# Value tables kept in SBUF and stacked on 64 rows, in a metaformer kernel on eight cores

## The chip, the cores and the metric

One Trainium2 chip, eight cores, one launch. All cores run the same program on their own share of the work. The metric is the device time of the slowest core in microseconds (us).

## What is computed

The reference is a network of two "metaformer" layers over x of shape (2, 32, 128, 128). The change lies in the first one's attention block; the part that matters, shortened:

```python
xa_n = _inorm(xa, norm_g[0], norm_b[0])              # xa: 64 images of 128x128
k = _fno_layer(xa_n, wK, wKs, bKs, (64, 64))         # 32 heads, 16x16 modes a corner
q = _fno_layer(xa_n, wQ, wQs, bQs, (64, 64))
v = _fno_layer(xa_n, wV, wVs, bVs, (128, 128))
scores = einsum('bhtd,bhsd->bhts', q, k) / sqrt(64 * 64)
attn_w = softmax(scores, axis=-1)                    # 32 images attend to 32 images, per head
out = einsum('bhts,bhsd->bhtd', attn_w, v)
projd = _fno_layer(out, wP, wPs, bPs, (128, 128))    # 32x32 modes, sums over the heads
attention = _inorm(projd + xa, norm_g[1], norm_b[1])
```

An `_fno_layer` multiplies the low modes of the two-dimensional spectrum by complex weights and adds a pointwise skip. Two mixer layers of the same kind, a spectral filter over the tokens (STU), a resampling convolution and a layer of experts (top 2 of 8) follow and are not touched.

## The kernel before, in words

Cores 0 to 3 hold the first batch entry, 4 to 7 the second. Each core owns 8 of its 32 images in the later stages, but computes the attention block for all 32 (NI = 32), since every image attends to every other. The program is a row of stages; each is a block with one instruction list per engine (sync, gpsimd, vector, scalar, tensor), ordered among each other by semaphores and closed by a barrier. The order within a list is written by hand. The first three stages are the ones that the diff touches.

**Spectrum stage** (L309 to 518). SP loads x in four parts and then the constants and weights. VectorE takes the statistics of the rows, normalises the rows of 24 images (`norm_rows`, L411 to 415; GpSimd does the last 8, L386 to 389), and then goes through eight slots of four images. In each slot `norm_in` (L424 to 432) writes the normalised images into `xn`, which has two slots; SP stores them to HBM (`xn_d`, L366 to 368), and a slot of `xn` is written again only when its store has landed. TensorE does the transform along rows (L500), ScalarE copies the result out of PSUM (L477), TensorE does the columns and a downsampled image (L508 to 511), VectorE copies the spectra (`s_xf`, L440) and their low modes (`s_xl`, L442, L443), and computes one of eight parts of the score weights (`att.weights.prepare`, the helper's line is L552). After the slots come the special rows of the score weights, the taps of a later filter, and the copy of the gram matrix. TensorE ends with the gram matrix of the downsampled images, 128 small products (L515 to 518), as soon as ScalarE has copied those images. GpSimd joins filter matrices (`mats.join`, L1897 and L1911) meanwhile. SP at last moves the low modes within SBUF into the three operands of the scores (L372 to 376), stores the spectra to HBM (`xf_d`, L377) and finishes the filter tables.

**Attention stage** (L702 to 840). SP loads the operands of the value tables (`ValueTables.load`, L266: weights of V and of the projection, 1 MB and 512 KB); GpSimd multiplies them into one table per head (`run`, L273 to 295), with three operations of ScalarE between (`skips`, L297); SP stores the table to HBM (`d_d`, L304). VectorE forms the products of spectra and weights for eight groups of modes, two of 128x1024 each (`kp` and `kq`, L770 to 774); `kq` has four slots in the buffer of x. TensorE sums them into scores (L828). Nine small operations (L777 to 783) and the softmax follow. SP issues, in this order: operands of the tables, two table stores, images (after all scores are done with x), half of the spectra, the tables back from HBM with heads on partitions (L663), and the other half of the spectra. ScalarE rounds the tables to fp32r (`split_high`, L679) and GpSimd takes the remainder (`split_low`, L683), which ends the stage.

**Mixing stage** (L843 to 1008). Sixteen steps n, two halves of the modes by eight groups of heads. TensorE fills two pairs of PSUM banks a step with the table, spread from heads to (head, image) rows by a product with `pick`, the high and the low part summed there: four products of 32 rows a pair (L963 to 972). VectorE multiplies a pair by the spectra in three products (L926, L927, L931), ScalarE copies one pair to SBUF (L942) and GpSimd does the fourth product from the copy (L912). TensorE sums the four over heads and images with the softmax weights (L974 to 982). In the first eight steps TensorE also does a skip product of the images (L1006), ScalarE copies it out (L945) and, after every fourth, issues four stores of it (L950); the next skip product waits for that copy, as it uses the same PSUM bank. ScalarE rounds the filter matrices (`mats.high`) before step 2, GpSimd splits them after steps 3 and 6, and SP fetches the next ones when that is done.

## Time and profile before

| | |
|---|---|
| three runs | 832.89, 833.01, 834.24 us; median 833.01 |
| profiled execution | 835.56 us; span 833.8 us on its slowest core (5) |
| spans of the eight cores | 813.9 to 833.8 us |
| mean granted clock of TensorE, by core | 0.782 to 0.822 |
| busy share, core 5 | PE 72%, DVE 61%, PE weight loads 52%, ACT 44%, POOL 23% |
| spectrum stage, core 5 | from 0 to 111.89 us |
| attention stage, core 5 | from 111.89 to 158.30 us |
| mixing stage, core 5 | from 158.30; its last copy ends at 251.57 us |

The granted clock is the share of full speed that the throttle allowed TensorE. The times of the page and of the trace are of one profiled execution, on its slowest core unless another is named; they start at the span's first instruction. PE is TensorE's matmul, PEld its weight load, DVE VectorE, ACT ScalarE, POOL GpSimd, SP the engine that issues most DMAs; a q behind a name is the engine's queue of other instructions, such as DMA issues.

### The profile page before, as it was taken

The page shows a single profiled execution, that of the slowest core. Times are in us where ns is not written, and L with a number is a line of the kernel's source. Part 1 is how long each engine was busy: PE and PEld are TensorE (multiplying, and loading weights), DVE is VectorE, ACT ScalarE, POOL GpSimd, SP SyncE. Part 2 cuts the span into 40 slices and gives each one's busy share as a digit, 9 for nine tenths or more (in the row PEclk, how much of TensorE's full clock was granted, in tenths as well). Part 3 has the DMA queues.
Part 4 walks back from the last instruction along what each step waited for, and adds up shares of the span by engine and source line. Part 5 has one row for each costly group of instructions (what it writes and reads, how often), then busy time and mean ns, then how long its engine had stood idle before and what let it go on. Part 6 is the DMA issues. An engine that isn't in the chain of part 4 may idle for free. (4 is left out here: it accounts for less than half of the span.)

```text
span 833.8 us, 9489 instructions; the slowest of 8 cores (813.9 to 833.8 us)
## 1 busy us (share of the span) xinstructions
PE 601.8 (72%) x3007; PEld 431.5 (52%) x3007; DVE 505.6 (61%) x1293; ACT 368.6 (44%) x809; POOL 195.6 (23%) x359
## 2 busy tenths in 40 slices
PE   0818842398794957888515549999999996599964
PEld 0514610122222536666303348999999886477753
DVE  4848779244681444867766158879787870622058
ACT  1604110132223535777245357778787763221024
POOL 0535016233563344344562000000000000000006
PEclk9957756566896558778655569999999996699958
DMA  6771155602526530000027745443435315100000
GB/s 186 204 253 39 29 143 129 129 0 51 160 30 141 127 102 1 1 2 0 1 69 182 184 117 162 118 136 95 155 97 127 116 39 113 40 0 1 1 0 25
DMA packets 78050, 73.05 MB, mean 88 GB/s; under 512 B 11585, under 2 KB 72897, under 8 KB 76210
## 3 DMA queue, kind: packets, MB, share of 16 engines
q1 hardware_dynamic: 72690, 64.07, 28.6%
q10 hardware_dynamic: 4736, 6.29, 2.8%
q0 software_dynamic: 576, 2.10, 0.8%
q8 instruction: 24, 0.39, 0.2%
q14 instruction: 24, 0.20, 0.1%
HBM read 57.12 MB, written 14.93 MB: 86 GB/s over the span
## 5 line engine op out<-in xcount | busy, mean ns | idle before, releaser
L2254 DVE TENSOR_TENSOR s_w_low<-s_psw,s_w_high 128x288 fp32r<-128x288 f32 (+1 forms) x256 | 106.3, 447 | 18.9 <-ACT s_w_high L2218 18.5
L2218 ACT ACTIVATE s_w_high<-s_psw 128x288 fp32r<-128x288 f32 (+1 forms) x256 | 100.8, 406 | 27.8 <-PE s_psw L152 26.6
L150 PE MATMUL s_psw<-s_t_high,s_x_high 128*128 128x288 f32 (+1 forms) x256 | 76.1, 297 | 17.8 <-DVE s_x_low L2245 17.7
L2238 DVE TENSOR_TENSOR s_t_low<-s_t_low,s_t_high 128x306 fp32r<-128x306 f32 (+1 forms) x128 | 59.0, 461 | 35.1 <-ACT s_t_high L2202 35.1
L151 PE MATMUL s_psw<-s_t_high,s_x_low 128*128 128x288 f32 (+1 forms) x256 | 75.6, 295 | 0.0
L152 PE MATMUL s_psw<-s_t_low,s_x_high 128*128 128x288 f32 (+1 forms) x256 | 75.5, 295 | 0.0
L2202 ACT ACTIVATE s_t_high<-s_t_low 128x306 fp32r<-128x306 f32 (+1 forms) x128 | 57.3, 448 | 25.2 <-DMA s_t_low<-g_d 15.2
L2367 POOL MEMSET stu_me_low<- 128x24 f32 x4 | 0.3, 122 | 266.4 <-POOLq L2095 266.4
L150 PEld LDWEIGHTS s_psw<-s_t_high,s_x_high 128*128 128x128 f32 x256 | 49.2, 192 | 24.4 <-DVE s_t_low L2238 19.2
L151 PEld LDWEIGHTS s_psw<-s_t_high,s_x_low 128*128 128x128 f32 x256 | 49.2, 192 | 5.3
L912 POOL TENSOR_TENSOR s_y<-big 128x1024 f32<-128x1024 f32 x16 | 37.9, 2370 | 48.9 <-ACT big L942 40.7
L152 PEld LDWEIGHTS s_psw<-s_t_low,s_x_high 128*128 128x128 f32 x256 | 49.1, 192 | 0.0
L970 PE MATMUL s_psd<-s_d_high,s_pick 32*128 32x512 f32 x64 | 18.8, 633 | 26.6 <-PEq L705 13.9
L500 PE MATMUL s_psa<-s_rows,s_xn 128*128 128x256 f32 x64 | 20.3, 475 | 22.0 <-DVE s_xn L431 21.4
L970 PEld LDWEIGHTS s_psd<-s_d_high,s_pick 32*128 32x128 f32 x64 | 7.1, 233 | 55.8 <-POOL s_d_low L683 14.0
L980 PE MATMUL s_psz<-s_y,prob_t 128*32 128x512 f32 x160 | 32.6, 792 | 0.9 <-DVE s_y L927 0.9
L1435 DVE BATCH_NORM_STATS2 st<-s_f 128x6 f32<-128x128 f32 x96 | 20.4, 276 | 19.5 <-ACT s_f L1601 19.5
L1706 PEld LDWEIGHTS s_psa<-s_rows,s_xg 128*128 128x128 f32 x128 | 20.4, 238 | 19.3 <-ACT s_xg L1625 11.1
L150 PE MATMUL s_acc<-s_w_high,stu_me_high 128*128 128x512 f32 x72 | 28.5, 396 | 1.1 <-DVE s_w_low L2254 1.1
L1706 PE MATMUL s_psa<-s_rows,s_xg 128*128 128x128 f32 x128 | 22.0, 330 | 9.9 <-ACT s_xg L1625 5.3
L500 PEld LDWEIGHTS s_psa<-s_rows,s_xn 128*128 128x128 f32 x64 | 14.3, 234 | 27.7 <-DVE s_xn L431 23.6
L152 PE MATMUL s_acc<-s_w_low,stu_me_high 128*128 128x512 f32 x72 | 28.4, 395 | 0.0
(453 smaller groups left out, 1595.2 us busy)
## 6 DMA issues: line engine op xcount, KB each, us to landing
s_t_low<-g_d SPq DMA_DIRECT2D x96, 153.0 KB
s_t_low<-g_d SPq DMA_DIRECT2D x32, 136.0 KB
xt_d<-xa ACTq DMA_DIRECT2D x16, 256.0 KB, 4.1
s_mload<-in_M_phi_plus SPq DMA_DIRECT2D x6, 512.0 KB, 7.5
s_mload<-in_M_phi_minus SPq DMA_DIRECT2D x6, 512.0 KB, 8.4
s_x_low<-xt_d SPq DMA_DIRECT2D x3, 1024.0 KB, 8.9
g_d<-big SPq DMA_DIRECT2D x2, 1120.0 KB, 13.9
acts<-in_x SPq DMA_DIRECT2D x4, 512.0 KB, 8.8
```

The costliest lines, as they stand in the source:

```text
L150: matmul(out, lhs[0], rhs[0], start=start, stop=False)
L151: matmul(out, lhs[1], rhs[0], start=False, stop=False)
L152: return matmul(out, lhs[0], rhs[1], start=False, stop=stop)
L500: mm = pe.matmul(ps_a[:, u, j, :], xn[:, u, j, :], rows[:, :], start=True, stop=True)
L912: p.tensor_tensor(halves(product(n, 2)), di_copy[:, n % 2, :, :], halves(x4[:, n // OCS, 1, :]), ALU.mult).then_inc(fourth, 1)
L970: mm = pe.matmul(out[:, h, :], mixing.pick[at:at + 32, oc, :], d[at:at + 32, nh, :], start=(part_ == 0), stop=(part_ == 1))
L980: mm = pe.matmul(psz[at:at + T, nh, :], w[:, oc, :], product(n, j)[:, 512 * h:512 * h + 512], start=(oc == 0 and j < 2), stop=(oc == OCS - ...
L1706: mm = pe.matmul(ps_a[:, t % 2, j, :], xg[:, t % 2, j, :], rows[:, :], start=True, stop=True)
L2202: act.activation(tf[0][:, m % RING, 0:width], raw[:, m % RING, 0:width], ACT.Copy).then_inc(t_high, 1)
L2218: act.activation(spread(w[0], n, q, s), bank(n, q, s), ACT.Copy).then_inc(w_high, 1)
L2238: v.tensor_tensor(tf[1][:, m % RING, 0:width], raw[:, m % RING, 0:width], tf[0][:, m % RING, 0:width].bitcast(F32), ALU.subtract).then_inc ...
L2254: v.tensor_tensor(spread(w[1], n, q, s), bank(n, q, s), spread(w[0], n, q, s).bitcast(F32), ALU.subtract)\
```

## The change

Spectrum stage: the normalised images lie in four slots, in the place of the first 16 images of x. The operands of the value tables are loaded here, the small ones ahead of the filter store, the large one (1 MB) into the place of images 16 to 31 when slot 4 comes up. `prepare` does two of its eight parts in each of the slots 0 to 3; special rows and small products (from the attention stage) follow in slot 4, the taps in slot 5. TensorE waits for all copies of the spectra before the gram matrix. SP waits for the image stores behind the store of the spectra.

Attention stage: GpSimd can make the value tables from the start. `kq` has two slots, in the buffers of the score weights. SP loads the spectra after two and four score steps, moves the tables within SBUF by eight DMAs (each 32 partitions, whose sources lie four partitions apart), and then loads the images. ScalarE rounds each half of the modes in two operations with a scale per partition, GpSimd splits it; the high part of a table lies on 32 rows and the low part on the next 32. The rounding of the filter matrices moves here.

Mixing stage: a fill is two products of 64 rows instead of four of 32. ScalarE copies the table of step n before the skip of step n - 1. SP issues the skip stores, after the four fetches of filter matrices. Two of the products' buffers move to a spare buffer.

```diff
 class ValueTables:
+        kx = k.x[:, :, :].rearrange("p i w -> p (i w)").rearrange("p (j f) -> p j f", f=512)
+        self.t, self.d, self.wv = kx[:, 0:2, :], kx[:, 2:4, :], kx[:, 4:8, :]
...
-    def load(self, sp):
+    def load_small(self, sp):
         a = self.a
-        sp.dma_start(self.wv[:, :, :], a["wV"]).then_inc(self.loaded, 16)
...
+    def load_values(self, sp):
+        sp.dma_start(self.wv, self.a["wV"]).then_inc(self.loaded, 16)
...
-    def store(self, s, c):
...
 def stage_spectrum(k, att, mats):
+        SLOTS = 4
...
-        xn = sb("s1_xn", [128, 2, STEP, HW])
+        xn = x[:, 0:SLOTS * STEP, :].rearrange("p (u j) w -> p u j w", j=STEP)
...
+            sp.dma_start(att.mixing.part[:, :], a["table_part"]).then_inc(att.mixing.part_loaded, 16)
+            att.tables.load_small(sp)
             filters.store(sp)
...
+            for s in range(NS):
+                if s == SLOTS:
+                    sp.wait_ge(rows_normed, 2)
+                    sp.wait_ge(xa_ready, 1)
+                    att.tables.load_values(sp)
+                sp.wait_ge(xn_ready, s + 1)
+                sp.dma_start(a["xn_d"][images(s)].rearrange("i h w -> h i w"), xn[:, s % SLOTS, :, :])\
+                  .then_inc(xn_stored[s % SLOTS], 16)
             sp.wait_ge(spec_copied, NS)
...
+            for u in range(SLOTS):
+                sp.wait_ge(xn_stored[u], 16 * NS // SLOTS)
             sp.wait_ge(att.x_loaded, 96)
...
-            def norm_in(s, u):
-                wait_count(v, rows_done, s + (-1))
-                wait_count(v, xn_stored[u], 8 * s + (-8 * u))
+            def norm_in(s):
+                u = s % SLOTS
+                if s >= SLOTS:
+                    v.wait_ge(rows_done, s - SLOTS + 1)
+                    v.wait_ge(xn_stored[u], 16 * (s // SLOTS))
...
-                    att.weights.prepare(v, s)
+                    if s < 4:
+                        att.weights.prepare(v, 2 * s)
+                        att.weights.prepare(v, 2 * s + 1)
+                    if s == 4:
+                        att.weights.special(v)
+                        att.weights.products(v)
+                    if s == 5:
+                        mats.taps(v)
...
             run_slots(pe, slot, NS + 1)
             pe.wait_ge(down_copied, NS)
+            pe.wait_ge(spec_copied, NS)
             for r in range(DS):
...
 class Mixing:
+    def move_tables(self, sp, tables, nh):
+        for h in range(2):
+            for part in range(2):
+                at = 32 * (2 * h + part)
+                sp.dma_start(self.raw[at:at + HEADS, nh, :, :], tables.d[bass.ds(2 * nh + h, HEADS, 4), :, :])\
+                  .then_inc(self.d_moved[nh], 16)
...
+    def round_tables(self, s, nh):
+
+        s.wait_ge(self.d_moved[nh], 64)
+        s.activation(self.d[:, nh, :, :], self.raw[:, nh, :, :], ACT.Copy, scale=self.part[:, 1:2]).then_inc(self.d_rounded, 1)
+        s.activation(self.raw[:, nh, :, :], self.raw[:, nh, :, :], ACT.Copy, scale=self.part[:, 0:1]).then_inc(self.d_rounded, 1)
+
+    def split_tables(self, p, nh):
+
+        p.wait_ge(self.d_rounded, 2 * nh + 2)
+        d = self.d[:, nh, :, :]
+        p.tensor_tensor(d, d.bitcast(F32), self.raw[:, nh, :, :], ALU.add).then_inc(self.d_split, 1)
...
         def _(sp):
-            tables.load(sp)
...
-            for c in range(2):
-                tables.store(sp, c)
-            sp.wait_ge(kq_used, 8)
+            for nh in range(2):
+                sp.wait_ge(kq_used, 2 * nh + 2)
+                att.mixing.load_spectra(sp, nh)
+            sp.wait_ge(tables.made, 2)
+            for nh in range(2):
+                att.mixing.move_tables(sp, tables, nh)
+            for nh in range(2):
+                sp.wait_ge(att.mixing.d_moved[nh], 64)
             att.mixing.load_images(sp)
-            sp.wait_ge(scores_done, 1)
-            att.mixing.load_spectra(sp, 0)
-            sp.wait_ge(tables.stored, 32)
-            att.mixing.load_tables(sp)
-            att.mixing.load_spectra(sp, 1)
...
-                if n >= 4:
-                    v.wait_ge(kq_used, n - 3)
...
+                if n >= 2:
+                    v.wait_ge(kq_used, n - 1)
...
             tables.skips(s)
+            s.wait_ge(att.mixing.part_loaded, 16)
+            att.mixing.round_tables(s, 0)
             s.wait_ge(shifted, 1)
             s.activation(sx[:, :, :], sc[:, :, :], ACT.Exp).then_inc(exped, 1)
-            att.mixing.split_high(s)
+            att.mixing.round_tables(s, 1)
+            mats.high(s, 0)
...
 def stage_mix(k, att, mats):
...
+            for i in range(ROUNDS):
+                sp.wait_ge(skip_copied, 4 * i + 4)
+                for part in range(PARTS):
+                    sp.dma_start(sub(a["sk_d"], part * SPAN + i * 2048, [[PIX, T], [512, 4], [1, 512]]),
+                                 xout[T * part:T * part + T, i, :, :]).then_inc(skip_stored[i], 16)
+            sp.wait_ge(skip_stored[1], 16 * PARTS)
...
+            def keep_skip(n):
+                s.wait_ge(skip_done, n + 1)
+                s.activation(xout[:, n // 4, n % 4, :], psz[:, 1, :], ACT.Copy).then_inc(skip_copied, 1)
+
             for n in range(STEPS):
-                if n == 2:
-                    mats.high(s, 0)
...
                 s.activation(di_copy[:, n % 2, :, :], pair(n, 1), ACT.Copy).then_inc(di_copied, 1)
-                if n < 4 * ROUNDS:
-                    s.wait_ge(skip_done, n + 1)
...
+                if 1 <= n <= 4 * ROUNDS:
+                    keep_skip(n - 1)
...
-                for part_, d in enumerate((d_high, d_low)):
-                    for h in range(2):
-                        at = 32 * (2 * c + h)
-                        mm = pe.matmul(out[:, h, :], mixing.pick[at:at + 32, oc, :], d[at:at + 32, nh, :],
-                                       start=(part_ == 0), stop=(part_ == 1))
+                for h in range(2):
+                    at = 64 * h
+                    mm = pe.matmul(out[:, h, :], mixing.pick[at:at + 64, oc, :], d[at:at + 64, nh, c, :], start=True, stop=True)
```

## Rows read from the trace of the kernel before

**Rows 1.** Span and mean granted clock of two cores.
```profile
core 0: 827.0 us, clock 0.820
...
core 5: 833.8 us, clock 0.782
```

**Rows 2.** Timeline, spectrum stage, core 5: start, us, engine, line, operation, count [idle].
```profile
57.97 1.11 DVE L431 TENSOR_SCALAR s_xn<-xa,s_scale,norm_b 128x128 f32<-128x128 f32 x4 [11.25 <-DMA xn_d<-s_xn]
...
67.35 2.57 POOL L1897 TENSOR_TENSOR s_mm<-s_mm,s_mload 128x1024 f32<-128x1024 f32 x1 [12.54 <-ACT s_mload L1881]
...
67.75 3.02 DVE L431 TENSOR_SCALAR s_xn<-xa,s_scale,norm_b 128x128 f32<-128x128 f32 x4
...
81.41 1.89 POOL L1911 TENSOR_TENSOR s_mm<-s_mm,s_sq 128x1024 f32<-128x1024 f32 x1
...
89.80 2.39 PE L500 MATMUL s_psa<-s_rows,s_xn 128*128 128x256 f32 x8
...
96.97 5.01 DVE L440 COPY s_xf<-s_psx 64x256 f32<-64x256 f32 x1
```

**Rows 3.** Timeline, VectorE of core 0, end of the spectrum stage.
```profile
94.37 0.42 DVE L440 COPY s_xf<-s_psx 64x256 f32<-64x256 f32 x1 [1.47 <-PE s_psx L511]
...
94.97 0.41 DVE L552 TENSOR_TENSOR s_ci<-s_wq,s_skip 128x256 f32<-128x256 f32 x1
...
96.33 5.13 DVE L552 TENSOR_TENSOR s_t<-s_wq,s_wk 128x256 f32<-128x256 f32 x1
```

**Rows 4.** Timeline, attention stage, core 5.
```profile
111.89 0.39 ACT L813 ACTIVATE s_factors<-s_cr 128x256 f32<-128x256 f32 x1 [14.94 <-PEq L312]
...
120.91 1.52 POOL L276 TENSOR_TENSOR s1b_wv<-s1b_wv,s1b_herm 128x64 f32<-128x64 f32 x4 [37.61 <-DMA s1b_fac<-in_wPs]
...
129.66 1.21 DVE L774 TENSOR_TENSOR acts<-s_xw,s_factors 128x1024 f32<-128x1024 f32 x1
...
132.60 1.26 POOL L294 TENSOR_TENSOR s1b_herm<-s1b_herm,s1b_wv 128x512 f32<-128x512 f32 x1
...
154.83 1.06 ACT L679 ACTIVATE s_d_high<-s_d_low 128x1024 fp32r<-128x1024 f32 x1 [13.05 <-DMA s_d_low<-d_d]
155.96 2.34 POOL L683 TENSOR_TENSOR s_d_low<-s_d_low,s_d_high 128x1024 fp32r<-128x1024 f32 x1 [17.38 <-ACT s_d_high L679]
```

**Rows 5.** Windows, core 5: us, busy PE, PEld, DVE, ACT, POOL, PEclk, DMA, GB/s.
```profile
124.00:128.00 4.00, 2.67 (x32) 0.66 (x32) 4.00 (x5) 2.36 (x3) 3.68 (x4) 0.81 0.00 0
204.00:208.00 4.00, 4.00 (x14) 1.19 (x18) 0.42 (x1) 1.51 (x2) 0.38 (x1) 0.50 0.00 0
236.00:240.00 4.00, 3.85 (x36) 1.07 (x28) 4.00 (x5) 1.21 (x2) 2.62 (x2) 1.00 0.00 0
```

**Rows 6.** Timeline, mixing stage, core 5.
```profile
163.38 1.21 DVE L926 TENSOR_TENSOR s_y<-s_psd,big 128x1024 f32<-128x1024 f32 x1
...
203.92 2.08 PE L1006 MATMUL s_psz<-acts,mix_t 128*128 128x512 f32 x2
...
205.93 0.79 PE L970 MATMUL s_psd<-s_d_high,s_pick 32*128 32x512 f32 x2
...
207.08 1.93 PE L980 MATMUL s_psz<-s_y,prob_t 128*32 128x512 f32 x8
...
210.65 0.72 PE L970 MATMUL s_psd<-s_d_high,s_pick 32*128 32x512 f32 x2
...
217.97 3.25 ACTq L950 DMA_DIRECT2D sk_d<-acts  x4
...
223.52 1.21 DVE L926 TENSOR_TENSOR s_y<-s_psd,big 128x1024 f32<-128x1024 f32 x1
```

**Rows 7.** DMA issues: destination, queue, count, KB each, median us to landing.
```profile
acts<-xn_d SPq DMA_DIRECT2D x4, 512.0 KB, 8.2
...
s_d_low<-d_d SPq DMA_DIRECT2D x4, 128.0 KB, 13.2
...
s_xl<-s_xl SPq DMA_DIRECT2D x2, 64.0 KB, 2.4
```

More of the change, by code:

```diff
@@ L499, in slot @@
                     for j in range(STEP):
-                        mm = pe.matmul(ps_a[:, u, j, :], xn[:, u, j, :], rows[:, :], start=True, stop=True)
+                        mm = pe.matmul(ps_a[:, u, j, :], xn[:, t % SLOTS, j, :], rows[:, :], start=True, stop=True)
                     mm.then_inc(rows_done, 1)
@@ L612, in special, with products @@
         self.n = link.n
+    def products(self, v):
+        G = HEADS // 4
+        for g in range(4):
+            r, o = slice(32 * g, 32 * g + 32), slice(G * g, G * g + G)
+            v.tensor_tensor(self.qk[r, :], self.skip[r, 0, o], self.skip[r, 1, o], ALU.mult).then_inc(self.chain, 1)
+            v.tensor_tensor(self.vp[r, :], self.vec[r, 0, o], self.vec[r, 1, o], ALU.mult).then_inc(self.chain, 1)
+        self.n += 8
+        v.wait_ge(self.chain, self.n)
+        v.tensor_scalar(self.qk[:, :], self.qk[:, :], 1.0 / 64, None, ALU.mult).then_inc(self.chain, 1)
+        self.n += 1
+        v.wait_ge(self.chain, self.n)
 class Mixing:
@@ L697, in __init__ @@
         self.weights = ScoreWeights(k, ctx)
+        self.tables = ValueTables(k, ctx)
         self.big = k.sb("big", [128, 8192], ctx=ctx)
@@ L708, in stage_attention @@
         kp = att.big[:, :].rearrange("p (m o i) -> p m o i", m=8, i=NI)
-        kq = k.x[:, :, :].rearrange("p i w -> p (i w)").rearrange("p (m o i) -> p m o i", m=4, i=NI)
+        kq = att.weights.both[:, :, :].rearrange("p j f -> p (j f)").rearrange("p (m o i) -> p m o i", m=2, i=NI)
+        att.mixing.raw = sb("s2_raw", [128, 2, 2, 512])
         G = HEADS // 4
@@ L761, in _ @@
             mats.join_end(p, 0)
-            att.mixing.split_low(p)
+            for nh in range(2):
+                att.mixing.split_tables(p, nh)
         @block.vector
@@ L855, in stage_mix @@
         mixing = att.mixing
-        x4, d_high, d_low, xin, xout = mixing.x4, mixing.d_high, mixing.d_low, mixing.xin, mixing.xin
-        y = sb("s4_y", [128, 7, HALF])
+        x4, d, xin, xout = mixing.x4, mixing.d, mixing.xin, mixing.xin
+        y = sb("s4_y", [128, 6, HALF])
+        spare = (att.tables.wp[:, :, :].rearrange("p u f -> p (u f)"), att.big[:, 8192 - HALF:8192])
         di_copy = att.big[:, 4096:6144].rearrange("p (u h f) -> p u h f", u=2, h=2)
@@ L881, in product @@
             i = 4 * (n % 2) + j
-            return y[:, i, :] if i < 7 else att.big[:, 8192 - HALF:8192]
+            return y[:, i, :] if i < 6 else spare[i - 6]
         def halves(t):
```

107 lines of the change are left out of this document (36 added, 71 removed).

## The prediction

> **What bounds the kernel now.** I read the cores first: core 5 ends last, at 833.8 us, core 0 at 827.0 [rows 1]. The diff touches three stages, which follow one another behind barriers, so each is read from a timeline of core 5 for the wait that ends last in it. In the spectrum stage VectorE waits 11.25 us, to 57.97, for the first store of the normalised images, because there are only two slots; later its copy of the last spectrum takes 5.01 us instead of 0.42, and all that ends the stage (moves of the low modes, store of the spectra, barrier) follows it [rows 2, 3]. In the attention stage, from 111.89, VectorE's score products are over at 130.87, but ScalarE sits 13.05 us to 154.83 for the value tables, which go through HBM and queue behind images and spectra; their rounding and split end the stage at 158.30 [rows 4]. In the mixing stage the steps 1 to 8 take 223.52 - 163.38 = 60.1 us, 7.5 each. In every such step there is a skip product; TensorE's granted clock is often 0.50, its lower level of 1.2 GHz, as over 204 to 208, and 1.00 in the later steps, as over 236 to 240; and ScalarE does the skip copy of a step before the table copy of the next, with 3.25 us of DMA issues in its queue at 217.97 (two such groups) [rows 5, 6].
>
> **Spectrum stage: four slots.** Slots 2 and 3 no longer wait. The wait for the first store passes to slot 4, which before began at 67.75 [rows 2]. That store lands no earlier than 57.97; five more issues and 0.56 MB (the small operands of the value tables) now stand ahead of it on SP's queue. I take 60.0; bounds 58.0 (hidden) and 66.2 (a whole 8.2 us, the landing of the 512 KB loads [rows 7]). The stores of slots 1 to 3 are due a slot later each. The load of the large value table, before the fifth store, waits for GpSimd's last images, done by 67.35 - 12.54 = 54.8 [rows 2]; it holds up only stores that nothing needs before the stage's end. The score weights are prepared in half as many slots, and special rows, small products and taps come ahead of the last copy. From slot 4 to the end of slot 7's normalising VectorE has: four of 1.11 = 4.4; three copy groups of 94.97 - 94.37 = 0.6 each, 1.8; 17 weight operations of 0.44 = 7.5; some 20 small ones, at most half of 0.41 each, 4; together 17.7 us [rows 2, 3]. Taps and one copy group lie beside TensorE's tail. GpSimd's joins stay: five of its instructions ran between 67.35 and 83.3, and a group of VectorE caught by one took 3.02 instead of 1.11, so 1.9 each or 9.5 together [rows 2]; some now fall into the wait before 60, so I take 7.5. TensorE's tail from the last row products to the last copy is 96.97 - 89.80 = 7.2 [rows 2]. Last copy: 60.0 + 17.7 + 7.5 + 7.2 = 92.4.
>
> **The wait ahead of the gram.** The copy of 5.01 us ran beside the 128 small gram products; on core 0 an operation that reads SBUF alone was held 5.13 us in the same place, against 0.41 just before [rows 2, 3]. So the source is not what matters, and TensorE waiting for the copies frees them: 0.42, over at 92.8 instead of 101.98. **Gain 9.2.** The gram ends some 5 us later, inside the 111.89 - 101.98 = 9.9 us from the last copy to the next stage [rows 2, 4]. Bounds: 58.0 without a stall gives 83.7 (gain 18); 66.2, every stall and copies still held give a loss of 4. The Trainium skill, "PSUM — Partial Sum Buffer", section "PSUM bank collisions raise a hardware error", has two engines on different banks run clean, and has the chip flag a meeting and not stall it; gram and copied spectrum lie in different banks, so by it the copy's length has another cause, the wait would give nothing and the sum would lose 4.6 us. Core 0's row is of SBUF alone and so is no matter of banks; I go by the two rows, and the rule is a rival below.
>
> **Attention stage**, counted from its start (111.89 before, so 0). Loads of the tables are gone: GpSimd's run, which waited to 9.0 and lasted from 120.91 to 133.86, 12.95 us, starts at 0.3 and ends at 13.2 [rows 4]; two joins of 2.57 [rows 2] follow and are over by 18.4, before its first split. Spectra are issued by then (their buffers are free after two and four score steps; today they wait for all scores). Eight moves within SBUF follow, at most 3.25/4 = 0.8 us an issue [rows 6], I take 0.6. No row shows 128 KB moved between partitions four apart; the nearest is 64 KB within SBUF, 2.4 us, and the other end is the 13.2 us of today's table loads, which stand in a queue [rows 7]. I take 3.0, since little else is in flight: half 0 at 18.6, half 1 at 21.0. ScalarE rounds half 0 in two of 1.06: 20.7 [rows 4]. The score products end at 130.87, so at 19.0 [rows 4]; the two score weights' slots instead of four cost nothing there, as TensorE keeps within a product of VectorE. With 1.5 allowed for TensorE's last sums and three operations of 0.42 [rows 3] the scores are ready for Exp at 21.8 (the small products ahead of them are gone to the spectrum stage). GpSimd's split of half 0 (2.34, to 23.1 [rows 4]) can hold an operation of VectorE: Exp done at 24.0. Behind that wait stand on ScalarE the rounding of half 1 and of the filter matrices (2.1 each, the latter moved here from the mixing stage): 26.1 and 28.2; split 1: 28.5. Stage end 28.6 instead of 46.4. **Gain 17.8**, between 9 (moves landing in 13.2) and 19.5 (no hold). The images, loaded last, are issued from 21.0 and land in 8.2 [rows 7], by 31.6 with four issues; TensorE waits for them ahead of its fourth fill, a little before the second step's products (163.38) and so some 4 us after 158.30 [rows 4, 6], here at 32.6: they cost nothing unless the moves slip.
>
> **Mixing stage.** ScalarE copies a step's tables before the skip of the step before, and SP issues the skip stores. Then nothing in a step waits for the skip, and TensorE's own work sets the pace. At 0.50 [rows 5, 6]: skip product 205.93 - 203.92 = 2.01; an old fill (two pairs) 207.08 - 205.93 = 1.15, so a stacked one 0.57, two per step; eight sums 210.65 - 207.08 = 3.57; together 6.72. At 0.81, the level of 124 to 128 in the attention stage [rows 5], 6.72 x 0.50/0.81 = 4.15; at 1.00 half, 3.4, about VectorE's three products of 1.21 [rows 6]. Today TensorE stops in every step and the clock falls back; without the stops I take two steps at 0.50 (start of the stage) and six at 0.81: 38.3. **Gain 21.8**; bounds 6.4 (all at 0.50) and 33 (all at 1.00). Steps 9 to 15 have no skip and stay. SP issues eight skip stores (2 x 3.25 = 6.5 us [rows 6]) behind four matrix loads; behind them stand only the z stores, whose first comes after step 9. Were that cover gone they would cost the 6.5. Moving two products into the spare table buffer costs nothing: nobody else reads it by then.
>
> **Sum.** 9.2 + 17.8 + 21.8 = 48.8 us from the profiled execution's 835.56: 786.8. The median of the runs is 2.55 lower: 784.2. A core whose clock was better gains less in mixing (core 0 needs only 7 less to become the last [rows 1]), so I say 785. About 0.2%, 1.7 us, is what a measurement can tell from no change.
>
> **Rivals.**
> 1. The clock stays at 0.50 in steps 1 to 8, as it does over 204 to 208 with TensorE busy all of it [rows 5]. Gain there 6.4, total 800. For: that row. Against: 236 to 240 at 1.00, equally busy [rows 5]. Chance 0.17.
> 2. The moves land as late as today's loads: the attention stage gains 9, total 794. For: they share the queues with spectra just issued. Against: only 1 MB is ahead. 0.10.
> 3. The stacked 64-row products do not run side by side, so the change doesn't halve a fill: 0.57 more for each of two fills a step at 0.50, 0.36 at 0.81, together 6.6: 791. For: no row shows them. Against: today's 32-row pairs do, two in 0.72 at 210.65 [rows 6]. 0.06.
> 4. What held the two operations was not the gram products, and the wait gives nothing: 790. The page's rule above says as much. For: other engines ran there too. Against: both rows lie in the gram. 0.05.
> 5. Slower than before: moves between partitions four apart run one at a time and slowly. Images, rounding and the mixing stage all wait for them. To eat 48.8 us the eight must last 56 instead of 7.3 us, 7 us each; at 8 each the time is 842. For: the unknown stride. Against: 2.4 us for 64 KB [rows 7]. 0.04.
>
> **How the numbers follow.** The forecast has 0.58, the rivals 0.42. Range: 800 of rival 1, with the moves late too, gives 809; mixing at 1.00 and attention at 19.5 give 772, a little of the spectrum's upper end 770. Rival 5 and other ends that meet stay outside. Faster by over 0.2%: all but rival 5, a remainder of 0.02 in which terms cancel, and one of 0.02 in which they turn: 0.92; same 0.02; slower 0.06.
>
> **What would show it.** Right: VectorE's longest wait in the spectrum stage moves to slot 4 and shrinks to about 6 us; the last spectrum copy takes 0.4; from ScalarE's first copy of the attention stage to the first mixing product some 30 instead of 48 us; no wait of ScalarE over 3 us for tables but at half 0; mixing steps 1 to 8 near 4.2 to 4.8 with a granted clock over 0.8. Wrong: a store wait beyond 64, operations of VectorE stretched by GpSimd adding over 10 us, images later than the first sums, or steps still near 7.

## The result and the profile after

The changed kernel takes 792.18 us (median of four runs, 790.62 to 795.39), the kernel before 833.62 in the runs beside it: a ratio of 0.952, with a 95% interval of 0.946 to 0.957. Some executions of either kernel fall in a slower state, with a lower granted clock on one half of the chip: the medians here and below are of all runs, the ratios and intervals of the others alone. Predicted were 785, range 770 to 809. The profiled execution took 791.38 us against a forecast of 786.8.

The cores view of the changed kernel comes first, as in [rows 1]:

```profile
core 3: 789.6 us, clock 0.824
...
core 5: 788.4 us, clock 0.827
...
die 0 (median of its cores): 780.8 us, clock 0.827
die 1 (median of its cores): 780.4 us, clock 0.827
```

(A die is one half of the chip: cores 0 to 3 or 4 to 7.)

The slowest core is now core 3, but core 5 is within 1.2 us of it and 45.4 us faster than in [rows 1], so core 5 can still be read against the rows of before. Its timeline in the spectrum stage:

```profile
35.08 6.69 SPq L272 DMA_DIRECT2D s1b_fac<-in_wVs  x1
41.81 1.55 SPq L272 DMA_DIRECT2D s1b_fac<-in_wPs  x1
43.41 2.90 SPq L2036 DMA_DIRECT2D g_d<-big  x2
46.36 14.60 SPq L373 DMA_DIRECT2D xn_d<-acts  x4
...
64.62 1.11 DVE L440 TENSOR_SCALAR acts<-xa,s_scale,norm_b 128x128 f32<-128x128 f32 x4 [4.95 <-DMA xn_d<-acts]
...
95.10 0.42 DVE L449 COPY s_xf<-s_psx 64x256 f32<-64x256 f32 x1 [0.94 <-PE s_psx L525]
```

The wait for the first store has moved to slot 4 and shrunk from 11.25 us [rows 2] to 4.95, and the last copy takes 0.42 instead of 5.01. But the first image store is issued only at 46.36, since an issue of two tiny loads held SP's queue for 8.2 us, and VectorE's wait for it ends at 64.62, not 60. The attention and mixing stages of the same core:

```profile
106.55 0.39 ACT L842 ACTIVATE s_factors<-s_cr 128x256 f32<-128x256 f32 x1 [11.07 <-PEq L312]
...
112.76 7.26 SPq L692 DMA_DIRECT2D big<-xf_d  x8
120.07 5.03 SPq L699 DMA_DIRECT2D s_raw<-acts  x8
130.60 1.15 ACT L711 ACTIVATE s_d<-s_raw,s_part 128x1024 fp32r<-128x1024 f32 x1 [19.88 <-DMA s_raw<-acts]
...
132.78 2.90 SPq L686 DMA_DIRECT2D acts<-xn_d  x4
...
140.28 1.23 DVE L965 TENSOR_TENSOR s_y<-s_psd,big 128x1024 f32<-128x1024 f32 x1 [1.94 <-PE s_psd L1003]
...
146.27 0.79 PE L1003 MATMUL s_psd<-s_d,s_pick 64*128 64x512 f32 x2 [5.25 <-DMA acts<-xn_d]
```

```profile
143.68 1.22 DVE L965 TENSOR_TENSOR s_y<-s_psd,big 128x1024 f32<-128x1024 f32 x1
...
176.93 1.22 DVE L965 TENSOR_TENSOR s_y<-s_psd,big 128x1024 f32<-128x1024 f32 x1
...
177.50 8.45 SPq L929 DMA_DIRECT2D sk_d<-acts  x8
...
186.96 0.60 ACT L990 ACTIVATE acts<-s_psz 128x512 f32<-128x512 f32 x1 [8.26 <-DMA sk_d<-acts]
187.45 1.93 ACT L984 ACTIVATE big<-s_psd 128x1024 f32<-128x1024 f32 x2
188.50 1.23 DVE L970 TENSOR_TENSOR s_y<-s_psd,big 128x1024 f32<-128x1024 f32 x1 [5.13 <-ACT big L984]
...
209.81 0.60 ACT L992 ACTIVATE acts<-s_psz 128x512 f32<-128x512 f32 x1 [4.75 <-PE s_psz L1012]
```

What ScalarE's 13.05 us [rows 4] were before, its wait to 130.60 is now: the eight moves, issued from 120.07 on, land 8.2 us after their issue (median on this core; 5.4 to 8.2 on the eight). The images come late too (5.25 us of TensorE). The steps 1 to 8 then take 176.93 - 143.68 = 33.25 us instead of 60.1 [rows 6]. And there is a new wait: after step 9's table copy ScalarE sits 8.26 us until the skip stores have landed, because its copy of the first half's sums (L990) writes into their source; VectorE and TensorE run dry behind it. The windows view shows the clock of these stretches (columns as in [rows 5]):

```profile
152.00:160.00 8.00, 8.00 (x56) 2.29 (x48) 6.61 (x7) 3.32 (x5) 5.40 (x3) 1.00 0.00 0
160.00:168.00 8.00, 8.00 (x52) 2.17 (x44) 7.39 (x7) 3.04 (x4) 6.41 (x3) 1.00 0.00 0
168.00:176.00 8.00, 8.00 (x50) 2.36 (x46) 7.18 (x7) 3.03 (x4) 7.20 (x4) 1.00 0.13 37
184.00:192.00 8.00, 2.29 (x18) 0.47 (x14) 3.50 (x4) 2.43 (x3) 3.45 (x2) 0.92 0.66 217
```

TensorE is busy all the time and is granted 1.00, its level of 2.4 GHz, from step 3 on, against 0.50 to 1.00 in the same steps before; from 184 to 192 it stands still for most of the time.

### The profile page after: what moved, and what is told of

Its sections match the earlier page's. It is cut to its first block and busy times, and to the rows that moved or that the text cites. A ratio compares the mean times of both kernels' runs of the same rounds, so it can differ in the third digit from the quotient of the medians.

```text
span 789.6 us, 9368 instructions; the slowest of 8 cores (773.2 to 789.6 us)
## 1 busy us (share of the span) xinstructions
PE 570.5 (72%) x2943; PEld 418.8 (53%) x2943; DVE 492.1 (62%) x1293; ACT 372.1 (47%) x812; POOL 198.3 (25%) x360
## 5 line engine op out<-in xcount | busy, mean ns | idle before, releaser
L2250 ACT ACTIVATE s_w_high<-s_psw 128x288 fp32r<-128x288 f32 (+1 forms) x256 | 100.9, 407 | 28.0 <-PE s_psw L154 26.9
L152 PE MATMUL s_psw<-s_t_high,s_x_high 128*128 128x288 f32 (+1 forms) x256 | 76.1, 297 | 18.0 <-DVE s_x_low L2277 17.8
L514 PE MATMUL s_psa<-s_rows,acts 128*128 128x256 f32 x64 | 20.9, 486 | 24.6 <-DVE acts L440 24.6
L1738 PEld LDWEIGHTS s_psa<-s_rows,s_xg 128*128 128x128 f32 x128 | 19.7, 230 | 23.3 <-ACT s_xg L1657 15.3
L514 PEld LDWEIGHTS s_psa<-s_rows,acts 128*128 128x128 f32 x64 | 14.8, 242 | 29.9 <-DVE acts L440 24.2
L153 PE MATMUL s_acc<-s_w_high,stu_me_low 128*128 128x512 f32 x72 | 28.4, 395 | 0.0
L2682 POOL TENSOR_TENSOR s_part_b<-s_kept,s_g 128x512 f32<-128x512 f32 x2 | 3.0, 1511 | 99.1 <-DVE s_g L2610 99.1
L1012 PE MATMUL s_psz<-s_y,prob_t 128*32 128x512 f32 x160 | 26.7, 665 | 1.4 <-DVE s_y L966 1.1
L1003 PE MATMUL s_psd<-s_d,s_pick 64*128 64x512 f32 x64 | 17.2, 556 | 13.4 <-DMA acts<-xn_d 4.8
```

The costliest lines, as they stand in the source:

```text
L152: matmul(out, lhs[0], rhs[0], start=start, stop=False)
L153: matmul(out, lhs[1], rhs[0], start=False, stop=False)
L514: mm = pe.matmul(ps_a[:, u, j, :], xn[:, t % SLOTS, j, :], rows[:, :], start=True, stop=True)
L1003: mm = pe.matmul(out[:, h, :], mixing.pick[at:at + 64, oc, :], d[at:at + 64, nh, c, :], start=True, stop=True)
L1012: mm = pe.matmul(psz[at:at + T, nh, :], w[:, oc, :], product(n, j)[:, 512 * h:512 * h + 512], start=(oc == 0 and j < 2), stop=(oc == OCS - ...
L1738: mm = pe.matmul(ps_a[:, t % 2, j, :], xg[:, t % 2, j, :], rows[:, :], start=True, stop=True)
```

## The experiments

The total is the slowest of eight cores, and two runs of one kernel can lie 11 us apart (787.81 and 798.82 in *moves first*). Much of that can come from the stages after mixing, which the change leaves alone: in the profiled execution of the changed kernel they take 571 to 582 us, by core. So each run is read by stage as well: from its one profiled execution, the median over the eight cores of four numbers of the timeline. A is the start of the attention stage (ScalarE's first copy), B the time from there to VectorE's first mixing product, C steps 1 to 8 (its second to its tenth step start, like 143.68 and 176.93 above), D from there to ScalarE's last copy of the sums. Where the changed kernel's spectrum stage is left as it is, A lies between 102.5 and 106.2 in these runs, so a difference under 4 us in A tells nothing. Each ratio is to the kernel before as measured beside that run (median 830.3 to 833.6), so it is not the quotient of two rows.

| run | median us | ratio to before (95%) | A | B | C | D |
|---|---|---|---|---|---|---|
| before | 833.62 | | 113.2 | 48.7 | 55.5 | 27.0 |
| changed | 792.18 | 0.952 (0.946 to 0.957) | 106.2 | 31.8 | 33.4 | 31.5 |
| no gram wait | 789.97 | 0.953 (0.946 to 0.961) | 104.1 | 32.4 | 33.4 | 31.7 |
| skip copy first | 793.42 | 0.958 (0.949 to 0.967) | 104.2 | 32.2 | 41.2 | 30.0 |
| stores first | 783.91 | 0.946 (0.939 to 0.952) | 103.6 | 32.5 | 33.5 | 26.4 |
| small loads later | 789.45 | 0.950 (0.942 to 0.958) | 104.1 | 32.2 | 32.4 | 31.0 |
| before + gram wait | 830.36 | 0.998 (0.994 to 1.002) | 109.0 | 48.9 | 54.2 | 27.4 |
| old order and stores | 802.03 | 0.967 (0.959 to 0.975) | 103.3 | 31.6 | 47.8 | 26.7 |
| moves first | 793.63 | 0.956 (0.947 to 0.964) | 102.5 | 29.6 | 39.9 | 30.8 |
| Exp first | 791.39 | 0.955 (0.946 to 0.964) | 103.0 | 31.4 | 34.4 | 31.6 |
| fills twice | 793.18 | 0.955 (0.952 to 0.959) | 104.8 | 33.1 | 35.6 | 29.0 |
| two slots | 799.47 | 0.963 (0.960 to 0.967) | 116.6 | 31.7 | 35.5 | 30.0 |
| spectra last | 787.27 | 0.947 (0.943 to 0.951) | 105.8 | 29.8 | 33.9 | 30.8 |
| all mended | 785.29 | 0.942 (0.937 to 0.948) | 103.5 | 29.7 | 30.1 | 26.4 |

**1. No gram wait.** The changed kernel without its new wait.

```diff
             pe.wait_ge(down_copied, NS)
-            pe.wait_ge(spec_copied, NS)
```

> The changed kernel without TensorE's wait for the copies of the spectra ahead of the gram matrix. Theory (the burst of small gram products holds VectorE): of the last three copies of the spectra one or more lie in the gram and take 4 to 5 us together instead of 0.9; median start of the attention stage over the cores 106.2 -> some 110; time 792.2 -> 796. Rival (the hold of the kernel before had another cause, as the rule on banks would have it): the copies stay at 0.4 and 0.25, the stage starts within 0.5 us of 106.2, time 791.5 to 792.5.

The last copies stay at 0.42 and 0.25 on all eight cores, as the rival said; A (104.1) and the time (789.97) are about 2 us below its numbers, within the spread. Timeline of core 5 of this kernel, where L531 is the gram:

```profile
95.70 0.25 DVE L451 COPY s_xl<-s_psx 64x64 f32<-64x64 f32 x1
95.79 4.63 PE L531 MATMUL s_psa<-s_xd 64*32 64x32 f32 x128 [0.47 <-ACT s_xd L495]
95.84 0.25 DVE L452 COPY s_xl<-s_psx 64x64 f32<-64x64 f32 x1
```

The last copies are all but over when the gram starts, and take their 0.25. In the changed kernel VectorE has no weight work left ahead of its last copy, so the wait protects nothing there. A stretch with less spread than A says the same: from the end of ScalarE's last copy of the downsampled images, which lets the gram begin, to its first copy of the attention stage it is 10.8 us with the wait and 10.8 without (medians; 10.7 to 11.5 and 10.4 to 10.9 by core). Whether the gram holds VectorE at all needs the next one.

**2. The wait alone.** The kernel before with that one line.

```diff
             pe.wait_ge(down_copied, NS)
+            pe.wait_ge(spec_copied, NS)
```

> The kernel before with one line more: TensorE waits for the copies of the spectra ahead of the gram matrix. Theory (something in the burst of small products holds one operation of VectorE for nearly its length, whatever it reads): the last copy ends some 4.5 us earlier (its start, median over the cores, 101.6 -> 97), takes 0.42 on every core, one later operation of VectorE takes 3 to 5 us inside the gram, and the attention stage starts at 109 to 110 instead of 113.2; time 3 to 4 us less than before. Rival (the long operations are not the gram's doing, as the changed kernel without the wait has none): no operation over 1 us in the gram, but also no gain beyond the order of the copies, the stage starting within 1.5 us of 113.2.

A falls by 4.2 us, as the theory said, and later operations are held instead, though two or three of them share it on each core. Core 0:

```profile
97.76 0.42 DVE L440 COPY s_xf<-s_psx 64x256 f32<-64x256 f32 x1
...
98.36 2.02 DVE L553 TENSOR_TENSOR s_ci<-s_ci,s_t 128x256 f32<-128x256 f32 x1
...
98.62 4.25 PE L518 MATMUL s_psa<-s_xd 64*32 64x32 f32 x128 [1.67 <-DVE s_xl L443]
...
100.42 2.43 DVE L553 TENSOR_TENSOR s_t<-s_wq,s_wk 128x256 f32<-128x256 f32 x1
...
102.89 0.42 DVE L553 TENSOR_TENSOR s_ci<-s_ci,s_t 128x256 f32<-128x256 f32 x1
```

Operations of 0.42 us take 2.02 and 2.43 inside the gram and 0.42 behind it. So the hold moves with the gram, and meets operations that read SBUF alone. No other engine is left as its cause: on core 0 of the kernel before, GpSimd and ScalarE do nothing from 96.45 to 101.50, the length of the gram, and the DMA engines are busy for 0.03 of it or less. The stretch of run 1 is 15.3 us in the kernel before and 12.0 with the wait (14.1 to 15.7 and 11.4 to 12.9 by core), so the line is worth 3.3 us of the stage there. The total (0.998, 0.994 to 1.002) can't tell so little from nothing. How small products on TensorE hold VectorE is not shown. Why those two copies of run 1 were not held is open; the later of them ended 0.30 us after the gram began.

**3. Old order in ScalarE's mixing list.**

```diff
-                if 1 <= n <= 4 * ROUNDS:
-                    keep_skip(n - 1)
+                if n < 4 * ROUNDS:
+                    keep_skip(n)
```

> The changed kernel with ScalarE's old order in the mixing stage: the skip copy of a step ahead of the table copy of the next; the stores stay on SP. Theory (that order makes TensorE stop in every step and lose its clock): steps 1 to 8, median over the cores, 33.4 -> 45 to 53 us, granted clock there well under 1.00, time 804 to 811. Rival (the stacked fills and the stores taken off ScalarE did it): 33 to 37 us, time under 796.

C grows by 7.8 us, short of the theory's 12 and well beyond the rival's 4. On core 5 a step is 4.4 to 4.5 us instead of 3.77. The window of steps 3 and 4 of core 5:

```profile
156.00:164.00 8.00, 7.15 (x42) 1.89 (x42) 6.59 (x6) 2.06 (x4) 7.04 (x3) 1.00 0.00 0
```

TensorE stops for about a tenth of the time and yet keeps 1.00, against "well under 1.00" in the theory. So the order is worth its stop, and not, in this kernel, the clock.

**4. Old order and ScalarE's own stores.** As 3, and with the skip stores back in ScalarE's list and out of SP's.

```diff
+                if n < 4 * ROUNDS and n % 4 == 3:
+                    i = n // 4
+                    s.wait_ge(skip_copied, n + 1)
+                    for part in range(PARTS):
+                        s.dma_start(sub(a["sk_d"], part * SPAN + i * 2048, [[PIX, T], [512, 4], [1, 512]]),
+                                    xout[T * part:T * part + T, i, :, :]).then_inc(skip_stored[i], 16)
```

> The changed kernel with both of ScalarE's old habits in the mixing stage: the skip copy ahead of the next table copy, and the skip stores issued by ScalarE. What is left of the change there is the stacked fills and the rounding of the filter matrices moved away. Theory (the issues of 3.25 us a group stall ScalarE, and with it all engines, twice in steps 4 to 8): steps 1 to 8 41.2 (old order alone) -> 44 to 48 us, and from step 9 on 30.0 -> 27, since the stores are early again; time 793 to 797. Rival (the issues are hidden): within 1 us of 41.2.

The theory's numbers for the stages: C 41.2 -> 47.8, D 30.0 -> 26.7 (the total, 802, is above what was said). The two groups of issues cost 6.6 us in C, while early stores give 3.3 back in D. Part of the 6.6 is clock. Windows of core 5 (columns as before):

```profile
148.00:156.00 8.00, 6.72 (x42) 1.81 (x42) 6.00 (x6) 3.03 (x4) 3.78 (x3) 1.00 0.00 0
156.00:164.00 8.00, 4.41 (x28) 1.24 (x24) 3.99 (x5) 1.62 (x2) 5.21 (x3) 1.00 0.55 131
164.00:172.00 8.00, 7.29 (x32) 1.98 (x36) 5.55 (x5) 1.93 (x3) 3.34 (x2) 0.79 0.00 0
```

With the short stops of every step the clock stays at 1.00 (148 to 156); the longer one beside the first group of issues (158.58 to 161.42; TensorE busy for 4.41 of 8.00 us from 156 to 164) is followed by 0.79, while run 3 has 1.00 from 148 to 180. What is then left between 47.8 and the 55.5 of before, 7.7 us, belongs to the stacked fills, the rounding of the filter matrices and the rest of the clock, less TensorE's wait for the images, which the kernel before does not have; these were not taken apart further.

**5. Stores first.** The first group of skip stores (`store_skip(i)` is the body of the old loop over the two groups) ahead of SP's wait for the split and its fetches.

```diff
+            store_skip(0)
             sp.wait_ge(mats.m_split, 1)
             for n in range(4):
                 mats.fetch(sp, 8 + n)
+            store_skip(1)
```

> The changed kernel with the first four skip stores issued ahead of SP's wait for the split of the filter matrices and its four fetches. Theory (ScalarE's copy of the first half's sums at step 9 waits for these stores, 8.3 us on core 5, and with it VectorE and TensorE): that wait goes, from step 9 on 31.5 -> some 27 us as in the kernel before, time 792.2 -> 787.5. Rival (something else is as late, such as the fetches or the sums): 30 us or more, time over 790.5.

D is 26.4 on every core, and the total (783.91) is lower than expected, though its interval still overlaps that of the changed kernel. Core 5 of this kernel:

```profile
160.58 2.77 SPq L926 DMA_DIRECT2D sk_d<-acts  x4
...
177.75 0.60 ACT L993 ACTIVATE acts<-s_psz 128x512 f32<-128x512 f32 x1 [1.18 <-PE s_psz L1015]
```

The stores are issued 17 us before the copy of the sums, which now waits for TensorE alone. The new wait of the changed kernel was SP's order.

**6. Small loads later.** The tables' four small operands behind the large one.

```diff
-            att.tables.load_small(sp)
             filters.store(sp)
...
                     att.tables.load_values(sp)
+                    att.tables.load_small(sp)
```

> The changed kernel with the four loads of the value tables' small operands moved from ahead of the filter store to behind the large load, after four image stores. Theory (their issue holds SP's queue for some 10 us, since a queue is full there, and so the first image store): the first store of images is issued near 36 instead of 46 us on core 5, VectorE's wait for it ends at 57 to 61 instead of 64.6, the last copy of the spectra starts 3 to 5 us earlier than 95.0 (median), time 787 to 789. Rival (four stores in flight instead of two, or the loads of filter matrices, set when the first store lands): the wait still ends after 63, time over 791.

```profile
35.86 20.01 SPq L373 DMA_DIRECT2D xn_d<-acts  x4
...
60.20 0.64 SPq L272 DMA_DIRECT2D s1b_fac<-in_wVs  x1
...
61.50 2.58 DVE L440 TENSOR_SCALAR acts<-xa,s_scale,norm_b 128x128 f32<-128x128 f32 x4 [2.89 <-DMA xn_d<-acts]
```

On core 5 the first store is issued at 35.86, the same tiny load takes 0.64 to issue and not 6.69, and the wait ends at 61.50, half a microsecond beyond the theory's end; on the other seven cores the wait is gone. (In the nine profiles that keep the old place and four slots, four to seven cores have it, and it ends at 59.1 to 67.4.) What made the issue late is thus shown. But on core 5 the store was issued 10.5 us earlier and landed only 3.1 earlier, so its issue alone does not set when it lands; four stores in flight instead of two, the rival, may be a part of that and were not tested alone. What the edit is worth is not shown: the last copy starts 2.0 us earlier (93.1) and not 3 to 5, and A, 104.1, lies within the spread of the runs that keep the old place.

**7. Two slots.** The changed kernel with `SLOTS = 2`.

```diff
-        SLOTS = 4
+        SLOTS = 2
...
-                if s == SLOTS:
+                if s == 4:
```

> The changed kernel with two slots of normalised images instead of four, all else as it is. Theory (the slots are what the spectrum stage gains by, beside the order of the last copies): VectorE waits at slot 2 until the first store has landed (60 to 66), and the last copy of the spectra starts at 99 to 104 instead of 92 to 95 (medians of the runs so far); attention stage from 110 to 115; time 798 to 802. Rival (VectorE's own work sets the stage by now): last copy at 92 to 96, time within 2 us of 792.

The last copy starts at 105.2 (median) and A is 116.6, beyond the theory's ends; the time, 799.47, is within them. On core 0 VectorE waits at slot 2:

```profile
66.59 1.12 DVE L440 TENSOR_SCALAR acts<-xa,s_scale,norm_b 128x128 f32<-128x128 f32 x4 [20.54 <-DMA xn_d<-acts]
```

Against the 102.5 to 106.2 of the runs with four, the slots are worth 10 to 14 us here, more than the stage gained over the kernel before.

**8. Moves first.** SP's eight moves ahead of the loads of the spectra.

```diff
+            sp.wait_ge(tables.made, 2)
+            for nh in range(2):
+                att.mixing.move_tables(sp, tables, nh)
             for nh in range(2):
                 sp.wait_ge(kq_used, 2 * nh + 2)
                 att.mixing.load_spectra(sp, nh)
-            sp.wait_ge(tables.made, 2)
-            for nh in range(2):
-                att.mixing.move_tables(sp, tables, nh)
```

> The changed kernel with SP issuing the eight moves of the value tables ahead of the loads of the spectra, not behind them. Theory (the moves are slow, 8 us from issue to landing, since they queue behind 2 MB of spectra): ScalarE's wait for half 0 ends 4 us or more earlier, and the attention stage with the wait to the first product, median 31.8, becomes 27 to 29.5; time 788 to 790. Rival (they are as slow by themselves, from their stride of four partitions): 31 to 33 us, time unchanged or up to 3 us more, as the spectra are late.

```profile
119.90 5.19 SPq L699 DMA_DIRECT2D s_raw<-acts  x8
...
125.51 1.15 ACT L711 ACTIVATE s_d<-s_raw,s_part 128x1024 fp32r<-128x1024 f32 x1 [14.43 <-DMA s_raw<-acts]
...
148.49 0.79 PE L1003 MATMUL s_psd<-s_d,s_pick 64*128 64x512 f32 x2 [11.13 <-DMA acts<-xn_d]
```

Half 0, its fourth move issued by 122.5 (half of 5.19 on), is there at 125.51: 3.0 us, against 8 behind the spectra. From issue to landing the eight take 3.6 to 3.8 us (medians of the eight cores), against 5.4 to 8.2. B becomes 29.6. So it was not the stride that made them late, but the spectra ahead. What I had not foreseen is the other side of it: the spectra are issued right ahead of the images now, TensorE waits 11.13 us for these, and C takes back more than B gave; the time, 793.63, misses the theory's 788 to 790.

**9. Exp first.** Exp ahead of the rounding of half 0 in ScalarE's list.

```diff
-            att.mixing.round_tables(s, 0)
             s.wait_ge(shifted, 1)
             s.activation(sx[:, :, :], sc[:, :, :], ACT.Exp).then_inc(exped, 1)
+            att.mixing.round_tables(s, 0)
```

> The changed kernel with ScalarE's Exp ahead of the rounding of half 0, so that it doesn't stand behind the wait for the moves. Theory (images set the first sums): the attention stage gets 1 to 2 us shorter (31.8 -> 30 to 30.8), but TensorE's wait for the images in step 1 grows by as much, so steps 1 to 8 go from 33.4 to 34 to 35 and the time stays within 1.5 us of 792. Rival (the rounding chain sets both): 1.5 to 2 us gained in the time, steps 1 to 8 unchanged.

B is 31.4 and C 34.4: C and the total are as said, but B gained 0.3 us and not 1 to 2.

**10. Spectra last.** The second half of the spectra behind the images; it is needed from step 8 on.

```diff
+            sp.wait_ge(kq_used, 4)
+            att.mixing.load_spectra(sp, 1)
```

(behind the loads of the images, in place of the second turn of the loop over the spectra)

> The changed kernel with the second half of the spectra loaded behind the images, as it is needed only from step 8 on. Theory (the moves and the images are late because the data ahead of them fill the DMA engines): the moves land 2 to 4 us earlier, attention stage to the first product 31.8 -> 29.5 to 30.5; TensorE's wait for the images in step 1, 4.2 to 5.3 us, falls under 3; steps 1 to 8 33.4 -> 30 to 32; time 786 to 789. Rival (each transfer takes as long as it does by itself): both unchanged within 0.5 us, time 791 to 793.

B (29.8) and the time are as said, C, 33.9, is not: the moves are early (3.6 us from issue to landing on core 5), but TensorE still waits 3.0 to 5.1 us for the images, all 2 MB of them, as its first products come earlier as well.

**11. Fills twice.** Each stacked fill is done twice over into the same banks; the result is the same.

```diff
+                for again in range(2):
                     for h in range(2):
                         at = 64 * h
```

> The changed kernel with each stacked fill done twice over into the same banks, so four products a fill, as many as before. Theory (TensorE's own work sets the steps, 3.77 us each on core 5 at a granted clock of 1.00): each step has two more pairs of 0.43 to 0.50, steps 1 to 8 33.4 -> 39 to 42 us, from step 9 on up to 2 us more; time 798 to 802. Rival (VectorE's three products, 3.4 a step, or the waits for images set them): 33.4 to 36, time under 796.

The rival's numbers came (C 35.6, time 793.18), but not for its reason: a step still grows, to 4.24 instead of 3.77 at a granted clock of 1.00 (to 5.00 on cores 0 and 1, at 0.81), and core 5's TensorE is busy all the time. The theory had a pair's price wrong: 0.47 for two more pairs and not 0.86. The next start on TensorE shows a pair's price, in the changed kernel and then in this one, both core 5:

```profile
160.49 0.50 PE L1003 MATMUL s_psd<-s_d,s_pick 64*128 64x512 f32 x2
160.93 1.12 PE L1038 MATMUL s_psz<-acts,mix_t 128*128 128x512 f32 x2
```

```profile
160.84 0.74 PE L1004 MATMUL s_psd<-s_d,s_pick 64*128 64x512 f32 x4
161.50 1.12 PE L1039 MATMUL s_psz<-acts,mix_t 128*128 128x512 f32 x2
```

Two products take 0.44 to the next start, four 0.66: a further pair is 0.22 us, and the other 0.22 of the first one is paid once a fill. A single sum of as many columns took 3.57/8 = 0.45 at 0.50 [rows 6], so some 0.22 at 1.00 by estimate: the two products of a pair run side by side.

**12. All mended.** Edits 5 and 6, and the order of 10 with the images in two loads, each with its wait (the second at step 4).

```diff
             for nh in range(2):
                 sp.wait_ge(att.mixing.d_moved[nh], 64)
-            att.mixing.load_images(sp)
+            att.mixing.load_images(sp, 0)
+            att.mixing.load_images(sp, 1)
+            sp.wait_ge(kq_used, 4)
+            att.mixing.load_spectra(sp, 1)
...
-            pe.wait_ge(mixing.xin_loaded, 16 * PARTS)
+            pe.wait_ge(mixing.xin_loaded[0], 16 * PARTS)
...
+                    if n == 4:
+                        pe.wait_ge(mixing.xin_loaded[1], 16 * PARTS)
```

> The changed kernel with three edits together: the first skip stores ahead of the fetches, the small operands of the value tables behind the large one, and the second half of the spectra behind the images, which are loaded in two halves with a wait for each. Theory: from step 9 on 26.4 us as with the first edit alone; attention stage to the first product 29.5 to 30.5; steps 1 to 8 28 to 30, near VectorE's pace of 3.4 a step; time 777 to 781, faster than the kernel before by 6 to 7% and than the changed one by 11 to 15 us. Rival (the edits buy the same wait): no better than the first edit alone, 783 to 784.

The three stage numbers that were forecast came, or came within 0.1 (C 30.1). TensorE's first fill of the loop no longer waits for images (core 5):

```profile
137.78 0.79 PE L1008 MATMUL s_psd<-s_d,s_pick 64*128 64x512 f32 x2 [1.75 <-DVE s_y L971]
```

ScalarE's last copy of the sums starts at 193.0 (median), against 207.1 in the changed kernel and 198.7 with the stores alone. The profiled execution took 778.30 us, but the median of six runs is 785.29, outside the theory's 777 to 781: a ratio of 0.942 to the kernel before. Against the stores alone (0.946) the intervals overlap, so the total can't tell these two apart; the stages do.

## Why the prediction was right, and where it was not

Of the forecast 48.8 us, core 5 has 250.97 - 209.81 = 41.2 at its last copy of the sums (the copy that starts at 209.81 in the timeline above; before, it ended at 251.57 after 0.60); the time fell by 41.4. The sign, the three stages and the order of their sizes were right. But two of the signs that the prediction named for being wrong did show: a store wait beyond 64 (64.62), and images later than the first sums. The forecast by stage, for core 5:

| | forecast gain | measured | from |
|---|---|---|---|
| spectrum | 9.2 | 5.3 | 111.89 - 106.55 |
| attention, to the first product | 17.8 | 14.4 | 159.97 - 111.89 = 48.1; 140.28 - 106.55 = 33.7 |
| mixing, steps 1 to 8 | 21.8 | 26.9 | 60.1 - 33.25 |
| mixing, from step 9 on | 0 | -5.4 | 250.97 - 223.52 = 27.45; 209.81 - 176.93 = 32.88 |

- **Spectrum: the step "That store lands ... I take 60.0" failed.** The wait for it ended at 64.6, near the upper bound. The issue of the small loads, and not their bytes, held SP until 46.36. Without them the wait ends 3.1 us earlier (61.5, run 6), but runs that keep them have 60.7 to 66.2 on this core, so how much of the 4.6 us is theirs stays open. From slot 4 on the working was good: 64.62 to 95.10 is 30.5 us, and the sum had 17.7 + 7.5 + 7.2 = 32.4.
- **The wait ahead of the gram: the gain came, for a reason that I had not named.** The last copy takes 0.42 as forecast, and the stretch of run 1 fell from 15.3 to 10.8 us, about the 4.6 of the sum; but run 1 gives the same without the wait. By the timelines, what frees the copy is that the weight work of the last slots is gone from ahead of it; no run puts that work back alone. In the kernel before the wait does what was said, for 3.3 us (run 2). So rival 4 was right that the wait gives nothing, though not that the gram holds nothing, and its 4.6 us came all the same. The Trainium skill, "PSUM — Partial Sum Buffer", section "PSUM bank collisions raise a hardware error", has two engines that work on different banks run clean. Read as a price, it makes the wait worth nothing: the changed kernel agrees, at 10.8 us either way, but for want of anything to hold; the kernel before does not, and the operations of 2.02 us held in run 2 read SBUF alone, so they are no case of a meeting in a bank.
- **Attention: the step "I take 3.0, since little else is in flight" failed**, by its reason. With nothing issued just ahead, a move does land in 3.0 (run 8); but the same paragraph has the spectra issued just before, and these 2 MB were issued from 112.76 to 120.02, up to the first move, and took 7.4 us each to land (median). With the moves unhindered, B is 29.6, against the forecast 28.6 to the stage's end and 1.7 more to the first product. Rival 2, moves as late as the old loads, had the right direction at under half of its size.
- **The images: "they cost nothing unless the moves slip".** They slipped, and TensorE waited 5.25 us for them. Run 10 shows that the moves are not all of it: with B at 29.8 the images are still 3 to 5 us late. In the changed kernel it is 146.27 - 132.78 = 13.5 us from their first issue to their use, where I had 8.2 and 2.4 of issues.
- **Mixing, steps 1 to 8: the mechanism held, its size was low.** Two steps at 0.50 and six at 0.81 were taken, 38.3 us; two took 10.6, with the images' wait in them, and six 3.77 each, at 1.00, where the sum by that clock was 3.4. Rival 1, a clock that stays at 0.50, is out; so is rival 3, by the pair of 0.22 us. Of the 22 us by which the median of C fell, the order is 7.8, the stores 6.6, and the rest was not taken apart (runs 3 and 4). The reason that I gave for the clock, stops in every step, failed: in run 3 TensorE stops in every step and has 1.00. A fall to 0.79 is seen behind the longer stop beside ScalarE's issues (run 4), so the stores, and not the order, are what is seen to cost clock.
- **From step 9 on: the step "behind them stand only the z stores, whose first comes after step 9" failed.** I asked what stands behind the stores on SP's queue, and not who waits for their landing. ScalarE does, ahead of the copy of step 9's sums, and behind that wait stand its table copies. Run 5 gives back all of it (D 26.4, before 27.0).
- **Rival 5**, moves that run one at a time, is out by run 8.

That low and high ends met within the range is partly luck: the mixing steps made good what step 9 and the moves lost.

## What to carry to other kernels

When an issue is moved to another queue, list who waits for its *landing*, as well as what stands behind it in the queue: here one such wait took back a fifth of the mixing gain. A transfer is priced with what is in flight at its start, in the order of the queue, and a load that is needed only later (the second half of the spectra) goes behind those that are needed first. And a gain is credited to one line of a change only after that line alone has been taken out and put in.

## What was not expected of the hardware

- Issuing a tiny load from SP took 6.69 us at 35.08 of the changed kernel and 0.64 at 60.20 of run 6; on the eight cores of the changed kernel the first of the two took 2.48 to 7.52 us. What sets the price of an issue stays open. Busy DMA engines as such do not: on core 5 of the changed kernel their mean busy share was 0.11 over 36 to 40, inside the long issue; in run 6 it was full over 60 to 64, where the short one lies (the last two columns are this share and GB/s):

```profile
36.00:40.00 4.00, 3.64 (x17) 2.88 (x17) 4.00 (x13) 4.00 (x6) 2.52 (x3) 1.00 0.11 21
```

```profile
60.00:64.00 4.00, 0.00 (x0) 0.00 (x0) 2.50 (x4) 0.22 (x1) 3.15 (x2) 0.70 1.24 278
```

- Beside a burst of 128 small products on TensorE, operations of VectorE that read SBUF alone took 2.02 and 2.43 us instead of 0.42 (run 2), and 5.13 in [rows 3], with no other engine at work in [rows 3].
- TensorE kept a granted clock of 1.00 with 7.15 of 8.00 us busy in run 3, while 4.00 of 4.00 had 0.50 in [rows 5]: how busy it is in a stretch doesn't say which level it has there. Behind a stretch with 4.41 of 8.00 us busy it fell to 0.79 (run 4).
